# Attention a: turned probabilities of four or two heads in one PSUM bank, and the first head's own block turned with the second's

## The chip, the cores and the metric

One NeuronCore of a Trainium2 chip runs the whole program. The metric is device time in microseconds, the median of several executions. PE is the matmul engine (TensorE), DVE the vector engine, ACT the scalar engine, POOL the GpSimd engine.

## The reference

Four layers run one after the other on x of shape 4 x 512 x 512, each behind a layer norm and with a residual: attention a, a feed-forward layer with ternary weights, attention b, and the same feed-forward layer again. The change lies in attention a alone:

```python
q, k, v = h @ Wq, h @ Wk, h @ Wv          # 16 query heads, 4 key heads, head size 128, 512 tokens
qs, ks = softmax(q), softmax(k)            # over the head dimension, for the linear part
gl = log_sigmoid(k) / 16
S = S * exp(g_t) + k_t v_t^T;  o_t = q_t S          # gated linear attention, token by token
scores = rotary(q) @ rotary(k)^T * 128**-0.5        # causal softmax attention
attn = softmax(where(causal, scores, min));  y = attn @ v
out = (0.5 * y + 0.5 * o_gla) @ Wo
```

## The kernel before

Attention a is worked off in 64 steps. A step `s` stands for one key head (`s // 16`), one of the four sequences and one block of 128 tokens, `c = s % TPB` with `TPB` = 4. It handles the four query heads `h` = 0 to 3 that share the key head. Block `c` sees `c` past blocks and itself, so a step with c = 0 has no past block, and one with c = 3 has three. (In the tables `r = (s + 5) % 4` stands for work done once per sequence: r = 1, 2, 3, 0 go with c = 0, 1, 2, 3.) Matmul operands are kept as a high part and a low part (`_hi`, `_lo`), so each product is three matmuls.

Each engine has its program written out by hand in the loop `for s in STEPS`, and engines wait for each other by semaphores; each engine works its own list strictly in order. In step `s` the PE list is, shortened: turn (transpose) the queries of step s + 1 (L805); `turn_probs(s, 0)`; half of the query projection of step s + 2 (six matmuls of 512 columns, the first half of `project_q`); `turn_probs(s, 1)`; the other half; `turn_probs(s, 2)`; the scores of step s + 1 for heads 0 and 1; `turn_probs(s, 3)`; the state's matmuls; the output projection of step s - 1; the turned gated queries (L813); the scores for heads 2 and 3; the keys' work; `linear(s + 1)`; and `weigh_values(s)`.

`turn_probs(s, h)` on PE does two things. It turns head h's probabilities for the c past blocks into a bank of PSUM (L844); ACT copies them out as the high part (L1045, into `aa_pt_hi`) and DVE then subtracts to give the low part (L1235, into `aa_pt_lo`). And it turns head h's own block, the one on the diagonal (L848), into bank 7 (`b_d`), where it overwrites the product of the linear part, once DVE has taken that product out (L1227, `aa_lin`, semaphore `s_lnm`). `add_diag` on DVE (L1241) adds the two when all four heads are turned. `weigh_values(s)` at the step's end multiplies all of it with v.

The turned things share two banks, `b_t`, used in turn. The list `turned` holds their order, and the use at place i has to wait until the use at place i - 2 has been emptied:

```python
        def t_bank(*key):
            return b_t[t_turn[key] % 2]
            kind, *when = turned[t_turn[key] - 2] if t_turn[key] >= 2 else ("q", -1)
```

`("q", s + 1)` are the turned queries, emptied by ACT L1026 and then DVE L1205 (`aa_qt_lo`); `("g", s + 1)` the turned gated queries, emptied by DVE L1210 (`aa_qgt_lo`); `("c", k)` the decays (DVE L1159); `("k", k, 0)` and `("k", k, 1)` the turned keys (DVE L1185, and L1189, `aa_kgt_lo`); `("n", tile)` a turned layer-norm tile in the first 9 steps. So in a step with c > 0 the list reads q, p0, p1, p2, p3, g: p1 goes into the bank that q used and waits for DVE L1205.

Around them DVE also does the row maxima of the scores (L1215, `aa_mx`), which release ACT's exponentials (L1037), which release the reciprocal of the row sums (L1221, `aa_ri`); ahead of the first row maxima stands `aa_qmx` (L1142).

Of the kernel before, what the change touches and what calls it, by code (L numbers as in the profile page):

```python
# [14 lines left out]
P = 128  # L15
# [433 lines left out]
def attention_a_phase(nc, g, a, x_in, xt_dram):  # L449
# [6 lines left out]
    with ExitStack() as ctx:  # L456
# [36 lines left out]

        steps = [(s,) for s in range(S)]
# [10 lines left out]
        for s in STEPS:  # L505
# [4 lines left out]
            turned += [("p", s, h) for h in range(GRP)] if has(s) and s % TPB > 0 else []  # L510
# [26 lines left out]
        s_sc, s_tp, s_tpd = tally("sc", pairs), tally("tp", [x for x in heads if x[0] % TPB > 0]), tally("tpd", heads)  # L537
# [6 lines left out]
        s_pthi, s_plo = (tally(n, [x for x in heads if x[0] % TPB > 0]) for n in ("pthi", "plo"))  # L544
# [74 lines left out]
        with nc.Block() as block:  # L619
# [127 lines left out]
            def _(pe):  # L747
# [89 lines left out]
                def turn_probs(s, h):  # L837
                    c = s % TPB
                    pe.wait_ge(s_norm.sem, s_norm.at(s, h))
                    if c > 0:  # L840
                        bank = t_bank("p", s, h)
                        pe.wait_ge(*t_free("p", s, h))
                        for j in range(c):
                            ins = pe.transpose(bank[:, j * P:(j + 1) * P], prob[:, h, j * P:(j + 1) * P], g.ident[:, :])  # L844
                        ins.then_inc(s_tp.sem)
                    if h == 0:
                        pe.wait_ge(s_lnm.sem, s_lnm.at(s))
                    pe.transpose(b_d[:, h * P:(h + 1) * P], prob[:, h, c * P:(c + 1) * P], g.ident[:, :]).then_inc(s_tpd.sem)  # L848
# [88 lines left out]
            def _(ac):  # L937
# [102 lines left out]
                def turn_probs(s, h):  # L1040
                    c = s % TPB
                    if c > 0:
                        dst = pt[0][:, :].rearrange("p (j h t) -> p j h t", j=TPB, h=GRP)[:, 0:c, h, :]
                        ac.wait_ge(s_tp.sem, s_tp.at(s, h))
                        ac.activation(dst, t_bank("p", s, h)[:, 0:c * P].rearrange("p (j t) -> p j t", j=c),  # L1045
                                      ACT.Copy).then_inc(s_pthi.sem)
# [85 lines left out]
            def _(ve):  # L1132
# [97 lines left out]
                def turn_probs(s, h):  # L1230
                    c = s % TPB
                    if c > 0:
                        dst = [x[:, :].rearrange("p (j h t) -> p j h t", j=TPB, h=GRP)[:, 0:c, h, :] for x in pt]
                        ve.wait_ge(s_pthi.sem, s_pthi.at(s, h))
                        ve.tensor_tensor(dst[1], t_bank("p", s, h)[:, 0:c * P].rearrange("p (j t) -> p j t", j=c), f32(dst[0]),  # L1235
# [695 lines left out]
```

## Time and profile before

| | |
|---|---|
| median of 3 runs | 2993.76 us (2992.19 to 2995.3) |
| the profiled execution, its own time | 2988.31 us |
| its span, first to last instruction | 2986.1 us |
| its granted PE clock, mean | 0.968 of 2.4 GHz |
| PE busy over the span | 2775.6 us (93%) |
| DVE, ACT, POOL busy | 1879.9, 1384.5, 710.1 us |
| attention a, first to last turned queries | 49 to 1065 us of the span |

The profile comes from one execution. A matmul's end is modelled and reaches past the start of the next one, so PE looks busy a little longer than it is: in a full stream the starts of two 512-column matmuls lie 0.23 us apart at the full clock, though each is given 0.39 us. The hole that a wait leaves is read from starts.

### The profile page before, as it was taken

The page shows a single profiled execution, that of the slowest core. Times are in us where ns is not written, and L with a number is a line of the kernel's source. Part 1 is how long each engine was busy: PE and PEld are TensorE (multiplying, and loading weights), DVE is VectorE, ACT ScalarE, POOL GpSimd, SP SyncE. Part 2 cuts the span into 40 slices and gives each one's busy share as a digit, 9 for nine tenths or more (in the row PEclk, how much of TensorE's full clock was granted, in tenths as well). Part 3 has the DMA queues.
Part 4 walks back from the last instruction along what each step waited for, and adds up shares of the span by engine and source line. Part 5 has one row for each costly group of instructions (what it writes and reads, how often), then busy time and mean ns, then how long its engine had stood idle before and what let it go on. Part 6 is the DMA issues. An engine that isn't in the chain of part 4 may idle for free. (4 is left out here: it accounts for less than half of the span.)

```text
span 2986.1 us, 44588 instructions
## 1 busy us (share of the span) xinstructions
PE 2775.6 (93%) x15405; PEld 2353.0 (79%) x15405; DVE 1879.9 (63%) x3808; ACT 1384.5 (46%) x3375; POOL 710.1 (24%) x660
## 2 busy tenths in 40 slices
PE   6899999999999957999599999999999999998999
PEld 5788788888788845887477888888888888886887
DVE  6777777677777656432466666666666666665432
ACT  4566666566666545321334444444444444443321
POOL 2446555555555520000302101010101010000000
PEclk8999999999999986999799999999999999999999
DMA  4122212222221132000203102020202020003000
GB/s 168 67 90 89 77 59 78 85 72 85 75 75 61 40 117 117 1 1 5 63 1 71 36 12 46 3 55 1 57 1 57 1 57 1 1 1 117 15 18 25
DMA packets 73005, 149.44 MB, mean 50 GB/s; under 512 B 6304, under 2 KB 39632, under 8 KB 72528
## 3 DMA queue, kind: packets, MB, share of 16 engines
q1 hardware_dynamic: 72784, 146.59, 15.6%
q8 instruction: 127, 2.08, 0.3%
q14 instruction: 94, 0.77, 0.1%
HBM read 125.33 MB, written 21.23 MB: 49 GB/s over the span
## 5 line engine op out<-in xcount | busy, mean ns | idle before, releaser
L1653 ACT ACTIVATE ab_prob<-psum,ab_ng 128x512 f32<-128x512 f32 x256 | 176.3, 689 | 220.3 <-DVE ab_ng L1747 216.9
L1659 ACT ACTIVATE ab_pt_hi<-psum 128x512 fp32r<-128x512 f32 x256 | 139.6, 596 | 187.9 <-PE psum L1539 187.5
L84 PE MATMUL psum<-ab_xt_hi,ab_w_hi 128*128 128x512 f32 x512 | 205.3, 401 | 10.5 <-DVE ab_xt_lo L149 4.5
L1474 POOL TENSOR_TENSOR ab_w_lo<-ab_w_raw,ab_w_hi 128x1024 fp32r<-128x1024 f32 x16 | 40.2, 2514 | 735.0 <-ACT ab_w_hi L1629 735.0
L84 PE MATMUL psum<-ab_xt_hi,ab_w_lo 128*128 128x512 f32 x512 | 204.5, 399 | 0.0
L84 PE MATMUL psum<-ab_xt_lo,ab_w_hi 128*128 128x512 f32 x512 | 203.1, 397 | 0.0
L709 POOL TENSOR_SCALAR aa_prob<-aa_prob,aa_ri 128x128 f32<-128x128 f32 (+3 forms) x256 | 138.6, 554 | 260.9 <-DVE aa_ri L1221 260.9
L1470 POOL TENSOR_TENSOR ab_w_raw<-ab_w_raw,ab_w_sc 128x1024 f32<-128x1024 f32 x32 | 76.8, 2401 | 518.5 <-DMA ab_w_sc<-in_wq_scales 346.6
L1761 DVE TENSOR_TENSOR ab_pt_lo<-psum,ab_pt_hi 128x512 fp32r<-128x512 f32 x256 | 164.5, 683 | 48.6 <-ACT ab_pt_hi L1659 48.4
L84 PE MATMUL psum<-aa_wq_hi,aa_xs 128*128 128x512 f32 x512 | 194.5, 425 | 0.0
L1744 DVE TENSOR_REDUCE ab_mx<-psum 128x1 f32<-128x512 f32 x256 | 175.8, 687 | 1.4 <-PE psum L84 1.1
L1037 ACT ACTIVATE aa_prob<-psum,aa_mx 128x128 f32<-128x128 f32 (+3 forms) x256 | 132.5, 523 | 94.4 <-DVE aa_mx L1215 94.0
L84 PE MATMUL psum<-ab_w_hi,ab_xt_hi 128*128 128x256 f32 x512 | 147.3, 288 | 13.9 <-POOL ab_w_lo L1474 9.6
L84 PE MATMUL psum<-ab_pt_hi,ab_v_hi 128*128 128x256 f32 x512 | 149.0, 291 | 8.3 <-DVE ab_pt_lo L1761 8.2
L84 PE MATMUL psum<-ab_w_lo,ab_xt_hi 128*128 128x256 f32 x512 | 146.9, 287 | 0.0
L84 PE MATMUL psum<-ab_w_hi,ab_xt_lo 128*128 128x256 f32 x512 | 146.7, 287 | 0.0
L1755 DVE TENSOR_SCALAR ab_prob<-ab_prob,ab_ri 128x512 f32<-128x512 f32 x256 | 139.7, 546 | 9.0
L84 PE MATMUL psum<-ab_pt_lo,ab_v_hi 128*128 128x256 f32 x512 | 144.5, 282 | 0.0
L84 PE MATMUL psum<-ab_pt_hi,ab_v_lo 128*128 128x256 f32 x512 | 144.1, 281 | 0.0
L1777 DVE TENSOR_TENSOR g_x_res<-g_x_res,psum 128x512 f32<-128x512 f32 x128 | 88.0, 688 | 84.4 <-PE psum L84 83.8
L84 PE MATMUL psum<-ffn_xt_hi,wt_a 128*128 128x512 f32 x352 | 139.4, 396 | 1.4 <-DVE ffn_xt_lo L149 1.4
L84 PE MATMUL psum<-ffn_xt_hi,wt_b 128*128 128x512 f32 x352 | 139.4, 396 | 1.4 <-DVE ffn_xt_lo L149 1.4
(250 smaller groups left out, 8721.7 us busy)
## 6 DMA issues: line engine op xcount, KB each, us to landing
aa_xs<-xt_dram SPq DMA_DIRECT2D x112, 512.0 KB, 3.9
w_dram<-wt_a SPq DMA_DIRECT2D x1, 8448.0 KB, 23.4
xt_dram<-aa_xs SPq DMA_DIRECT2D x16, 512.0 KB, 2.9
wt_b<-w_dram SPq DMA_DIRECT2D x9, 768.0 KB, 10.2
qz_raw<-in_w SPq DMA_DIRECT2D x2, 2816.0 KB, 18.6
aa_stage<-in_Wo SPq DMA_DIRECT2D x16, 256.0 KB, 2.6
ab_w_raw<-in_wq_codes SPq DMA_DIRECT2D x8, 512.0 KB, 4.0
ab_w_sc<-in_wq_scales SPq DMA_DIRECT2D x32, 128.0 KB, 6.1
```

The costliest lines, as they stand in the source:

```text
L84: ins = pe.matmul(out, lhs, rhs, start=fresh and n == 0, stop=n == len(terms) - 1, skip_group_check=True)
L709: po.tensor_scalar(prob[:, h, 0:wide(n)], prob[:, h, 0:wide(n)], ri[:, h:h + 1], 1.0, ALU.mult, ALU.mult).then_inc(s_norm.sem)
L1037: ac.activation(prob[:, h, 0:wide(n)], b_sc[:, h % 2, 0:wide(n)], ACT.Exp, bias=mx[:, h:h + 1], accum_out=rs[:, h:h + 1]).then_inc(s_exp.sem)
L1470: po.tensor_tensor(w_raw[:, n, :], w_raw[:, n, :], w_sc[:, :], ALU.mult).then_inc(s_mul.sem)
L1474: po.tensor_tensor(w2[1][:, n, :], w_raw[:, n, :], f32(w2[0][:, n, :]), ALU.subtract).then_inc(s_wlo_vo.sem)
L1653: ac.activation(prob[:, t % 2, :], b_sc[t % 2][:, :], ACT.Exp, bias=ng[:, t:t + 1], scale=SCALE, accum_out=rs[:, t:t + 1]).then_inc(s_exp.sem)
L1659: ac.activation(pt[0][:, :, t * P:(t + 1) * P], b_t[t % 2][:, :].rearrange("p (j t) -> p j t", j=TPB), ACT.Copy).then_inc(s_thi.sem)
L1744: ve.reduce_max(mx[:, t:t + 1], b_sc[t % 2][:, :], AX_X).then_inc(s_mx.sem)
L1755: ve.tensor_scalar(prob[:, t % 2, :], prob[:, t % 2, :], ri[:, t:t + 1], None, ALU.mult).then_inc(s_norm.sem)
L1761: ve.tensor_tensor(pt[1][:, :, toks], b_t[t % 2][:, :].rearrange("p (j t) -> p j t", j=TPB), f32(pt[0][:, :, toks]), ALU.subtract).then_in ...
L1777: ve.tensor_tensor(x, x, bank(use)[:, :], ALU.add).then_inc(s_pj.sem)
```

## The change

A chunk with one past block (c = 1) turns that block of all four heads into one bank, and ACT and DVE each empty it with one instruction of 128 x 512 behind the fourth head; a chunk with two past blocks (c = 2) does the same for pairs of heads, behind the second and the fourth. A chunk with three past blocks is left as it is. The first head's own block is not turned in `turn_probs(s, 0)` any more but in `turn_probs(s, 1)`, in front of the second head's, and the wait for `s_lnm` moves there with it. With fewer uses of the two banks, the list `turned` reads q, p3, g, c for c = 1 and q, p1, p3, g, k0, k1 for c = 2.

```diff
+        def share(s):
+            return (0, 4, 2, 1)[s % TPB]
+        def fills(s, h):
+            return share(s) > 0 and h % share(s) == share(s) - 1
...
-            turned += [("p", s, h) for h in range(GRP)] if has(s) and s % TPB > 0 else []
+            turned += [("p", s, h) for h in range(GRP) if fills(s, h)] if has(s) else []
...
                 def turn_probs(s, h):
                     c = s % TPB
-                    pe.wait_ge(s_norm.sem, s_norm.at(s, h))
+                    if c > 0 or h > 0:
+                        pe.wait_ge(s_norm.sem, s_norm.at(s, h))
                     if c > 0:
-                        bank = t_bank("p", s, h)
-                        pe.wait_ge(*t_free("p", s, h))
+                        first = h - h % share(s)
+                        full = first + share(s) - 1
+                        bank = t_bank("p", s, full)
+                        if h == first:
+                            pe.wait_ge(*t_free("p", s, full))
                         for j in range(c):
-                            ins = pe.transpose(bank[:, j * P:(j + 1) * P], prob[:, h, j * P:(j + 1) * P], g.ident[:, :])
-                        ins.then_inc(s_tp.sem)
-                    if h == 0:
+                            col = (j * share(s) + h - first) * P
+                            ins = pe.transpose(bank[:, col:col + P], prob[:, h, j * P:(j + 1) * P], g.ident[:, :])
+                        if h == full:
+                            ins.then_inc(s_tp.sem)
+
+                    if h == 1:
                         pe.wait_ge(s_lnm.sem, s_lnm.at(s))
-                    pe.transpose(b_d[:, h * P:(h + 1) * P], prob[:, h, c * P:(c + 1) * P], g.ident[:, :]).then_inc(s_tpd.sem)
+                    for y in {0: (), 1: (0, 1)}.get(h, (h,)):
+                        pe.transpose(b_d[:, y * P:(y + 1) * P], prob[:, y, c * P:(c + 1) * P],
+                                     g.ident[:, :]).then_inc(s_tpd.sem)
...
                 def turn_probs(s, h):
-                    c = s % TPB
-                    if c > 0:
-                        dst = pt[0][:, :].rearrange("p (j h t) -> p j h t", j=TPB, h=GRP)[:, 0:c, h, :]
+                    c, w = s % TPB, share(s)
+                    if fills(s, h):
+                        dst = pt[0][:, :].rearrange("p (j n) -> p j n", j=TPB)[:, 0:c, (h + 1 - w) * P:(h + 1) * P]
                         ac.wait_ge(s_tp.sem, s_tp.at(s, h))
-                        ac.activation(dst, t_bank("p", s, h)[:, 0:c * P].rearrange("p (j t) -> p j t", j=c),
+                        ac.activation(dst, t_bank("p", s, h)[:, 0:c * w * P].rearrange("p (j n) -> p j n", j=c),
                                       ACT.Copy).then_inc(s_pthi.sem)
```

The same is done in DVE's `turn_probs`, and the tallies `s_tp`, `s_pthi` and `s_plo` count only the heads that fill a bank.

On DVE, in step 29 (c = 1), from the low part of the turned queries on, before the change (`aa_pt_lo` is the low part of the turned probabilities, `aa_wq_lo` a piece of weights that only some steps split):

```order
L1205 SCALAR_TENSOR_TENSOR aa_qt_lo<-psum,aa_qt_hi 128x512
L1221 RECIPROCAL aa_ri<-aa_rs 128x2
L1261 SCALAR_TENSOR_TENSOR aa_o_lo<-psum,aa_o_hi 128x512
L1235 TENSOR_TENSOR aa_pt_lo<-psum,aa_pt_hi 128x128
L1152 SCALAR_TENSOR_TENSOR aa_gl<-aa_raw_k,aa_gl 128x512
L1148 TENSOR_REDUCE aa_kmx<-aa_raw_k 128x4
L1235 TENSOR_TENSOR aa_pt_lo<-psum,aa_pt_hi 128x128
L1142 TENSOR_REDUCE aa_qmx<-aa_raw_q 128x4
L1136 TENSOR_TENSOR aa_wq_lo<-aa_stage,aa_wq_hi 128x512
L1235 TENSOR_TENSOR aa_pt_lo<-psum,aa_pt_hi 128x128
L1215 TENSOR_REDUCE aa_mx<-psum 128x2
L1235 TENSOR_TENSOR aa_pt_lo<-psum,aa_pt_hi 128x128
```

and the same stretch of DVE's list after it, one row further, to the addition of the own blocks:

```order
L1222 SCALAR_TENSOR_TENSOR aa_qt_lo<-psum,aa_qt_hi 128x512
L1238 RECIPROCAL aa_ri<-aa_rs 128x2
L1278 SCALAR_TENSOR_TENSOR aa_o_lo<-psum,aa_o_hi 128x512
L1169 SCALAR_TENSOR_TENSOR aa_gl<-aa_raw_k,aa_gl 128x512
L1165 TENSOR_REDUCE aa_kmx<-aa_raw_k 128x4
L1159 TENSOR_REDUCE aa_qmx<-aa_raw_q 128x4
L1153 TENSOR_TENSOR aa_wq_lo<-aa_stage,aa_wq_hi 128x512
L1232 TENSOR_REDUCE aa_mx<-psum 128x2
L1252 TENSOR_TENSOR aa_pt_lo<-psum,aa_pt_hi 128x512
L1258 TENSOR_TENSOR aa_lin<-psum,aa_lin 128x512
```

Four short rows are one long row, and it stands between the row maxima and the addition; three of the four rows that it replaces stood ahead of the maxima.

On PE, in step 30 (c = 2), the start of the step before the change (L805 turns the queries, L844 past blocks, L848 the own block, `aa_wq` rows the query projection):

```order
L805 MATMUL psum<-g_ident,aa_rot 128x128 x4
L844 MATMUL psum<-g_ident,aa_prob 128x128 x2
L848 MATMUL psum<-g_ident,aa_prob 128x128
L84 MATMUL psum<-aa_wq_hi,aa_xs 128x512
L84 MATMUL psum<-aa_wq_lo,aa_xs 128x512
L84 MATMUL psum<-aa_wq_hi,aa_xs 128x512 x2
L84 MATMUL psum<-aa_wq_lo,aa_xs 128x512
L84 MATMUL psum<-aa_wq_hi,aa_xs 128x512
L844 MATMUL psum<-g_ident,aa_prob 128x128 x2
L848 MATMUL psum<-g_ident,aa_prob 128x128
```

and after it:

```order
L813 MATMUL psum<-g_ident,aa_rot 128x128 x4
L857 MATMUL psum<-g_ident,aa_prob 128x128 x2
L84 MATMUL psum<-aa_wq_hi,aa_xs 128x512
L84 MATMUL psum<-aa_wq_lo,aa_xs 128x512
L84 MATMUL psum<-aa_wq_hi,aa_xs 128x512 x2
L84 MATMUL psum<-aa_wq_lo,aa_xs 128x512
L84 MATMUL psum<-aa_wq_hi,aa_xs 128x512
L857 MATMUL psum<-g_ident,aa_prob 128x128 x2
L864 MATMUL psum<-g_ident,aa_prob 128x128 x2
```

The first head's own block (L848, now L864) has moved behind six matmuls of the query projection; the number of PE instructions is the same.

## Rows read from the trace of the kernel before

**Rows 1.** The page: granted PE clock in tenths, 40 slices of the span

```profile
PEclk8999999999999986999799999999999999999999
```

**Rows 2.** Steps 29, 30: us, then busy (instructions) of PE, PEld, DVE, ACT, POOL, clock, DMA

```profile
542.22:557.73 15.51, 14.78 (x83) 12.44 (x81) 13.15 (x27) 11.50 (x36) 11.40 (x11) 1.00 0.37 134
557.73:575.51 17.78, 16.53 (x87) 13.00 (x86) 15.98 (x34) 11.70 (x33) 9.97 (x10) 1.00 0.21 59
```

**Rows 3.** Waits of PE, 55 to 1100 us: us in total, times, longest

```profile
PE psum L844 <- DVE aa_qt_lo L1205: 23.9, 32, 1.5
PE psum L848 <- DVE aa_lin L1227: 13.2, 8, 7.1
```

**Rows 4.** Waits of PE in steps 16 to 31, 336.09 to 594.41 us

```profile
PE psum L844 <- DVE aa_qt_lo L1205: 6.8, 9, 1.5
PE psum L844 <- DVE aa_kgt_lo L1189: 2.3, 4, 0.6
PE psum L848 <- DVE aa_lin L1227: 1.9, 2, 1.0
PE psum L84 <- DVE aa_qgt_lo L1210: 0.9, 2, 0.5
```

**Rows 5.** One of them: waits of PE in step 31 (c = 3)

```profile
PE psum L844 <- DVE aa_qt_lo L1205: 0.9, 1, 0.9
```

**Rows 6.** Timeline of PE, step 29's second head, then step 30's first

```profile
544.13 0.40 PE L84 MATMUL psum<-aa_wq_hi,aa_xs 128*128 128x512 f32 x1
544.88 0.30 PE L844 MATMUL psum<-g_ident,aa_prob 128*128 128x128 f32 x1 [0.36 <-DVE aa_qt_lo L1205]
...
559.94 0.33 PE L848 MATMUL psum<-g_ident,aa_prob 128*128 128x128 f32 x1 [0.91 <-DVE aa_lin L1227]
```

**Rows 7.** Waits of PE in steps 0 and 1, 62.09 to 101.26 us

```profile
PE psum L848 <- DVE aa_lin L1227: 7.6, 2, 7.1
```

**Rows 8.** Waits of PE in the last steps, 1051.9 to 1092 us

```profile
PE psum L844 <- DVE aa_qt_lo L1205: 1.2, 1, 1.2
```

**Rows 9.** Timeline of DVE in step 29 (c = 1)

```profile
544.05 0.69 DVE L1205 SCALAR_TENSOR_TENSOR aa_qt_lo<-psum,aa_qt_hi 128x512 fp32r<-128x512 f32 x1
544.65 0.15 DVE L1221 RECIPROCAL aa_ri<-aa_rs 128x2 f32<-128x2 f32 x1
...
547.56 0.69 DVE L1142 TENSOR_REDUCE aa_qmx<-aa_raw_q 128x4 f32<-128x512 f32 x1 [0.39 <-ACT aa_raw_q L957]
...
549.09 0.94 DVE L1215 TENSOR_REDUCE aa_mx<-psum 128x2 f32<-128x768 f32 x1
549.95 0.28 DVE L1235 TENSOR_TENSOR aa_pt_lo<-psum,aa_pt_hi 128x128 fp32r<-128x128 f32 x1
550.15 0.68 DVE L1241 TENSOR_TENSOR aa_lin<-psum,aa_lin 128x512 f32<-128x512 f32 x1
551.33 0.17 DVE L1221 RECIPROCAL aa_ri<-aa_rs 128x2 f32<-128x2 f32 x1 [0.50 <-ACT aa_prob L1037]
```

**Rows 10.** Timeline of DVE in step 30 (c = 2)

```profile
565.70 1.23 DVE L1215 TENSOR_REDUCE aa_mx<-psum 128x2 f32<-128x1024 f32 x1 [0.25 <-PE psum L84]
566.84 0.41 DVE L1235 TENSOR_TENSOR aa_pt_lo<-psum,aa_pt_hi 128x256 fp32r<-128x256 f32 x1
567.17 0.68 DVE L1241 TENSOR_TENSOR aa_lin<-psum,aa_lin 128x512 f32<-128x512 f32 x1
568.43 0.17 DVE L1221 RECIPROCAL aa_ri<-aa_rs 128x2 f32<-128x2 f32 x1 [0.58 <-ACT aa_prob L1037]
```

**Rows 11.** Timeline of DVE in step 18 (c = 2)

```profile
371.76 0.69 DVE L1142 TENSOR_REDUCE aa_qmx<-aa_raw_q 128x4 f32<-128x512 f32 x1 [1.04 <-ACT aa_raw_q L957]
```

**Rows 12.** Lines, 55 to 1100 us: ... xcount | busy us, mean ns | idle before

```profile
L1235 DVE TENSOR_TENSOR aa_pt_lo<-psum,aa_pt_hi 128x128 fp32r<-128x128 f32 x64 | 17.8, 279 | 0.0
L1045 ACT ACTIVATE aa_pt_hi<-psum 128x128 fp32r<-128x128 f32 x64 | 17.3, 276 | 14.6 <-PE psum L844 14.4
```

**Rows 13.** Timeline of ACT in step 29 (c = 1)

```profile
550.06 0.58 ACT L1037 ACTIVATE aa_prob<-psum,aa_mx 128x384 f32<-128x384 f32 x1 [1.51 <-DVE aa_mx L1215]
```

More of the change, by code:

```diff
@@ L536, in attention_a_phase @@
         s_int, s_u = tally("int", past), tally("u", open_)
-        s_sc, s_tp, s_tpd = tally("sc", pairs), tally("tp", [x for x in heads if x[0] % TPB > 0]), tally("tpd", heads)
+        s_sc, s_tp, s_tpd = tally("sc", pairs), tally("tp", [x for x in heads if fills(*x)]), tally("tpd", heads)
         s_qraw, s_qthi, s_qgthi, s_dhi, s_ohi = (tally(n, steps) for n in ("qraw", "qthi", "qgthi", "dhi", "ohi"))
@@ L543, in attention_a_phase @@
         s_qexp, s_exp = tally("qexp", heads), tally("exp", heads)
-        s_pthi, s_plo = (tally(n, [x for x in heads if x[0] % TPB > 0]) for n in ("pthi", "plo"))
+        s_pthi, s_plo = (tally(n, [x for x in heads if fills(*x)]) for n in ("pthi", "plo"))
         s_shi, s_slo = tally("shi", past), tally("slo", past)
@@ L1230, in turn_probs @@
                 def turn_probs(s, h):
-                    c = s % TPB
-                    if c > 0:
-                        dst = [x[:, :].rearrange("p (j h t) -> p j h t", j=TPB, h=GRP)[:, 0:c, h, :] for x in pt]
+                    c, w = s % TPB, share(s)
+                    if fills(s, h):
+                        dst = [x[:, :].rearrange("p (j n) -> p j n", j=TPB)[:, 0:c, (h + 1 - w) * P:(h + 1) * P] for x in pt]
                         ve.wait_ge(s_pthi.sem, s_pthi.at(s, h))
-                        ve.tensor_tensor(dst[1], t_bank("p", s, h)[:, 0:c * P].rearrange("p (j t) -> p j t", j=c), f32(dst[0]),
+                        ve.tensor_tensor(dst[1], t_bank("p", s, h)[:, 0:c * w * P].rearrange("p (j n) -> p j n", j=c), f32(dst[0]),
                                          ALU.subtract).then_inc(s_plo.sem)
```

## The prediction

> **What bounds the kernel now.** I read the page first: over attention a, which fills slices 1 to 14 of the span, the granted clock is at its full level but for the beginning [rows 1], so its time is PE's own work plus the holes in it. The stretches of two steps show the rest: in step 29 PE is busy 14.78 of 15.51 us and in step 30 16.53 of 17.78, and no other engine is full; but DVE, with 13.15 and 15.98 us, is near enough to it to matter [rows 2]. So only what removes PE's holes counts, and the question is who makes them. PE's waits over attention a have two large entries in the lines that the change touches: the second head's turn waits for the bank that the queries used, 23.9 us in 32 waits, and the first head's own block waits for `aa_lin`, 13.2 us in 8 [rows 3].
>
> A wait printed this way is too small, as a matmul's modelled end covers part of the hole. Where the queries' bank is waited for, two starts lie 0.75 us apart instead of 0.23, a hole of 0.52, and 0.36 is printed [rows 6]. I add 0.16 us for each wait.
>
> **The change, part by part.** I take the third set of 16 steps (16 to 31), which the sets behind it repeat, and then the odd ends.
>
> *The bank of the queries.* For c = 1 and c = 2 the second head does not need the queries' bank any more: for c = 1 all heads sit in the bank that the gated queries of the step before used, for c = 2 the queries' bank comes to the third head, behind six more matmuls. For c = 3 nothing changes. Of the set's 9 waits with 6.8 us [rows 4], c = 3 has four: 0.9 us in three of the steps [rows 5] and the longest one, 1.5, in the fourth [rows 4], 4.2 in all. That leaves 5 waits with 2.6 us, or 3.4 with the 0.16 for each, that go.
>
> *The first head's own block.* It moves behind six matmuls of 512 columns, 6 x 0.23 = 1.4 us. The waits for `aa_lin` are 1.9 us in 2 [rows 4], holes of 1.1 us each, shorter than 1.4; both vanish: 2.2 us. Other work of PE fills the time, as the six matmuls need nothing of this step. If they were not there to cover it, the 2.2 us would stay.
>
> *What a set could give* is then 3.4 + 2.2 = 5.6 us. In all: sets 2 to 4 give 3 x 5.6 = 16.8, of which the last one lacks some 0.7 where no next weights are split but has a hole of 1.2 + 0.2 us in its last steps [rows 8]. The first set is not in its rhythm. It has some holes of the same kind; I take 4 us. Its 7.1 us in step 1 [rows 7] are no gain of 7.1: PE waits there for a chain that starts with a transfer and comes back behind the six matmuls. Full gain: 16.8 + 0.7 + 4 = 21.5 us.
>
> *DVE's and ACT's own time.* A short subtraction takes 279 ns and a short copy 276 [rows 12], one of 512 columns 0.69 us [rows 9]. But DVE starts its next instruction before the last one's end: 0.20 us behind a short one (549.95 to 550.15) and 0.60 behind a long one (544.05 to 544.65) [rows 9]; 0.33 behind one of 256 columns (566.84 to 567.17) [rows 10]. So c = 1 gives back 4 x 0.20 - 0.60 = 0.20 us and c = 2 gives 4 x 0.33 - 2 x 0.60 = 0.12: 0.32 per four steps, 5 us over 64 steps if DVE were the bound. More important is where it lies. For c = 1, three of the four short ones stood ahead of the first row maxima, so these can start 0.6 us earlier as far as DVE goes; two of them stood ahead of `aa_qmx`, which has an idle 0.39 us ahead of it [rows 9] for ACT, and ACT waits there for a DVE result behind only one of them. I count 0.4. For c = 2 one of 0.60 replaces three of 0.33: 0.4 us, beside an idle 0.25 ahead of the maxima [rows 10].
>
> The Trainium skill, VectorE: DVE Perf Modes, section The TRN2 errata, gives a PSUM-source instruction 120 cycles and one per element at 0.96 GHz: 258 ns for 128 elements, 658 ns for 512, four short ones for one long one saving 0.37 us. The durations above agree within 8%, but the spacing does not: the trace's saving is 0.20. By the page's figures an estimate of DVE's relief would be 10 us where the rows give 5.
>
> *What comes back.* PE has a hole at the start of each c = 3: the first head waits for `aa_kgt_lo` (2.3 us in 4) [rows 4], the end of a chain on DVE that begins at the reciprocal of c = 2 [rows 10], behind exponentials and maxima. If PE gets ahead of DVE by more than DVE gets ahead too, that hole grows by the rest. For c = 1 there is a similar hole at the end of the step, for `aa_qgt_lo`, in 2 steps of the set [rows 4]. So per four steps I let PE's gain through up to what DVE follows. Steps 17 to 19: c = 1 gives back all but 0.4; c = 2 gives its hole of 1.1, and DVE follows, as it has 1.04 us idle in that step [rows 11]: 1.5. Steps 21 to 23: a hole of 0.5, DVE has the 0.4 and more: 0.5. Steps 25 to 27: 1.2 possible (0.5 and 0.7), 1.1 taken. Steps 29 to 31: 0.5 + 1.1 possible; the first maxima of c = 2 come 0.4 earlier from c = 1, 0.4 from the instructions and 0.25 from the idle time, some 1.1 to 1.2: I take 1.2. Sum: 1.5 + 0.5 + 1.1 + 1.2 = 4.3 us per set instead of 5.6. That is 8.6 for two sets, 3.8 for the last and 4 for the first: 16.4 us, say 16.5. The part of the 4 us that the first set's late start would hold back I put at nothing, as I cannot read it; between 1 and 6 is possible, the upper end if PE's six matmuls at step 1 are saved whole.
>
> *What is added.* One late long evacuation for c = 1. On ACT it is covered by 1.51 us idle ahead of the exponentials [rows 13]. On DVE it stands between the maxima and the reciprocal and is 0.60 - 0.20 = 0.40 us longer there; for c = 2 it is 0.60 - 0.33 = 0.27. The idle time ahead of the reciprocal is 0.50 and 0.58 [rows 9, 10], so both are hidden behind ACT's exponentials. Without this cover it is 0.67 us per four steps, 10.7 in all. `weigh_values`, which needs the results, is the last work of the step, which ends at 557.73 [rows 2]; the long subtraction would end near 550.6.
>
> **Sum.** The profiled execution took 2988.31 us, 5.4 below the median of 2993.76. 2988.3 - 16.5 = 2971.8 there; against the median 2977.3. I give 2977.
>
> **The rivals.**
>
> *All of it comes through.* DVE follows PE wholly, as its chain is released by PE's scores [rows 10], and the start saves its matmuls: 21.5 us and up to 4 more, 2968 to 2972. For it: idle time on DVE in each step. Against it: step 30, where DVE is busy 15.98 of 17.78 us [rows 2].
>
> *Most comes back at c = 3.* If DVE's chain in c = 2 is the real bound, PE only waits longer for `aa_kgt_lo`. What is left is 0 to 0.4 us per four steps and the end, 0 to 7 us: 2987 to 2994. For it: this wait is there in all four c = 3 steps of the set [rows 4]. Against it: the idle times of 0.25 and 0.58 us in this same chain [rows 10].
>
> *The late evacuation, slower.* Before, ACT and DVE emptied heads 0 to 2 while PE turned the next; now for c = 1 nothing is emptied before the fourth head. If ACT's exponentials come earlier by more than some 0.1 us (c = 1) relative to DVE, the slack of 0.50 no longer covers 0.40, and the whole chain from the reciprocal to `aa_kgt_lo` is late; with all PE gains turned into longer waits there, it costs up to 10.7 us: 3004. It decides from where the idle time ahead of the reciprocal falls to nothing. Against it: the reciprocal waits for the exponentials, which wait for the maxima on DVE itself, so the two move together.
> The Trainium skill, Perfetto Trace Analysis, section Optimizing Tensor Performance, says that independent groups should rotate through different PSUM banks so that emptying one overlaps the next. By this rule the change goes the wrong way, and it would be this rival; the trace so far shows the rotation itself as the wait [rows 4], so I give it little.
>
> *It does nothing.* The second head could wait just as long for its own probabilities from POOL. No wait for POOL is among PE's [rows 3, 4], so this is small: 2992 to 2995.
>
> **How the numbers follow.** Forecast (gain 11 to 20 us) 0.55; all comes through 0.14; most comes back 0.22; slower 0.05; nothing 0.04. A difference under 0.2%, 6 us, is what a measurement of this kernel can't tell from none. Most of the case "comes back" (0.13) lies under 6 us: faster 0.55 + 0.14 + 0.09 = 0.78, same 0.13 + 0.04 = 0.17, slower 0.05. The range leaves out the slower case, nothing, and half of what comes back, and the far end of a whole gain: 2968 to 2989.
>
> **What the profile after would show.** Right: PE's waits for `aa_qt_lo` at the turn of past blocks fall from 9 to 4 in a set, all in c = 3, and those for `aa_lin` are gone but for step 1; steps with c = 1 and c = 2 are some 0.4 to 1.2 us shorter, those with c = 0 as long as before; the waits for `aa_kgt_lo` grow by 0.1 to 0.4 each; idle time stays ahead of the reciprocal. Wrong: if `aa_kgt_lo` grows by 1 us, DVE was the bound; if an idle 0 ahead of the reciprocal shows, the late evacuation matters. A shift of POOL's instructions against DVE's, with which some DVE rows get longer, could move a few tenths per step either way, and I have not priced it.

## The result and the profile after

The changed kernel takes 2976.17 us (median of 5 runs, 2970.97 to 2979.33); the kernel before took 2993.76 in the same session (5 runs). The ratio is 0.9942, 95% interval 0.9931 to 0.9952: 17.6 us faster, where 16.8 were forecast against the median. The profiled execution took 2970.97 us, 17.3 less than the one before.

The page of the changed kernel, its head, busy times and granted clock:

```profile
span 2968.7 us, 44348 instructions
PE 2764.4 (93%) x15405; PEld 2349.7 (79%) x15405; DVE 1872.0 (63%) x3728; ACT 1380.5 (47%) x3295; POOL 723.2 (24%) x660
PEclk8999999999999977999799999999999999999999
```

DVE and ACT each have 80 instructions less. PE does the same work; its busy time is 11 us less. A matmul's modelled end reaches into each wait and there are fewer of them, which may be part of it. The granted clock over attention a reads as in [rows 1] in tenths; over the first 16 steps alone it is 0.97 before and 0.99 after.

PE's waits over attention a, 55 to 1090 us (us in total, times, longest), the answer to [rows 3]:

```profile
PE psum L857 <- DVE aa_qt_lo L1222: 14.8, 13, 1.6
...
PE psum L857 <- DVE aa_kgt_lo L1206: 7.4, 13, 0.6
PE psum L84 <- DVE aa_qgt_lo L1227: 4.2, 6, 0.9
...
PE psum L864 <- DVE aa_lin L1244: 3.6, 1, 3.6
PE psum L857 <- POOL aa_prob L717: 3.3, 5, 1.5
...
PE psum L84 <- DVE aa_wq_lo L1153: 1.9, 3, 0.6
```

32 waits for `aa_qt_lo` have become 13, 8 for `aa_lin` one. `aa_kgt_lo` stands at 7.4 as before. Two new names are `aa_wq_lo` and POOL's `aa_prob`, the head's own probabilities, and `aa_qgt_lo` has grown. The same view for steps 16 to 31, 328.39 to 582.57 us, against [rows 4]:

```profile
PE psum L857 <- DVE aa_qt_lo L1222: 4.7, 4, 1.6
PE psum L857 <- DVE aa_kgt_lo L1206: 2.3, 4, 0.6
PE psum L84 <- DVE aa_qgt_lo L1227: 1.4, 2, 0.9
PE psum L84 <- DVE aa_wq_lo L1153: 0.6, 1, 0.6
...
PE psum L857 <- POOL aa_prob L717: 0.2, 1, 0.2
```

Printed waits went from 11.9 [rows 4] to 9.0 in the first four lines of each, and with 0.16 for each of the 6 waits that are gone, 3.9 us. The set itself, before and then after (length, then busy times; PE, PEld, DVE, ACT, POOL, clock, DMA):

```profile
336.09:594.41 258.32, 246.01 (x1433) 208.33 (x1432) 187.94 (x394) 159.34 (x494) 143.43 (x148) 1.00 0.23 76
```

```profile
328.39:582.57 254.18, 244.22 (x1433) 208.63 (x1432) 186.07 (x374) 158.06 (x474) 146.97 (x148) 1.00 0.23 77
```

4.1 us. Steps 29, 30 and 31, the first two against [rows 2]:

```profile
531.26:546.24 14.98, 14.46 (x83) 12.51 (x82) 12.92 (x24) 11.21 (x33) 11.75 (x11) 1.00 0.37 137
546.24:563.59 17.35, 16.26 (x88) 12.96 (x86) 15.75 (x32) 11.49 (x31) 10.55 (x10) 1.00 0.21 61
563.59:582.57 18.98, 17.42 (x106) 14.89 (x107) 12.03 (x27) 9.19 (x30) 8.53 (x9) 1.00 0.21 66
```

The lengths of single steps, from the start of one's turned queries to that of the next, in us:

| step (c) | 17 (1) | 18 (2) | 19 (3) | 21 (1) | 22 (2) | 25 (1) | 26 (2) | 29 (1) | 30 (2) | 31 (3) |
|---|---|---|---|---|---|---|---|---|---|---|
| before | 16.39 | 17.01 | 18.90 | 14.96 | 15.79 | 14.93 | 16.50 | 15.51 | 17.78 | 18.90 |
| after | 15.87 | 15.80 | 19.02 | 14.29 | 15.79 | 14.29 | 15.92 | 14.98 | 17.35 | 18.98 |

Steps with c = 0 took 13.32 and take 13.30. In all, step 0 starts 1.2 us earlier, which is before anything that the change touches (among all kernels below its start spreads by 2.2 us). The first 16 steps gave 6.5 us, the next two sets 4.1 and 4.3, steps 48 to 61 2.7, and what follows in attention a 0.2: 19.0 us where the next stage begins (1106.8 us before, 1087.8 after). Of these 17.3 were left at the end of the span.

DVE in step 29, against [rows 9] (start, us, engine, line, idle time before):

```profile
537.55 0.94 DVE L1232 TENSOR_REDUCE aa_mx<-psum 128x2 f32<-128x768 f32 x1
538.42 0.68 DVE L1252 TENSOR_TENSOR aa_pt_lo<-psum,aa_pt_hi 128x512 fp32r<-128x512 f32 x1
539.01 0.68 DVE L1258 TENSOR_TENSOR aa_lin<-psum,aa_lin 128x512 f32<-128x512 f32 x1
539.80 0.17 DVE L1238 RECIPROCAL aa_ri<-aa_rs 128x2 f32<-128x2 f32 x1
```

The reciprocal starts 0.79 us after the addition, 0.60 of which is the addition's own spacing and part of the rest idle; by its modelled end 0.11 us are left of the 0.50. In step 30, against [rows 10]:

```profile
556.51 0.17 DVE L1238 RECIPROCAL aa_ri<-aa_rs 128x2 f32<-128x2 f32 x1 [0.32 <-ACT aa_prob L1054]
```

0.32 of 0.58 is left. So the late long subtraction is still covered in both, and in c = 1 by a tenth of a microsecond.

### The profile page after: what moved, and what is told of

Its sections match the earlier page's. It is cut to its first block and busy times, and to the rows that moved or that the text cites. A ratio compares the mean times of both kernels' runs of the same rounds, so it can differ in the third digit from the quotient of the medians.

```text
span 2968.7 us, 44348 instructions
## 1 busy us (share of the span) xinstructions
PE 2764.4 (93%) x15405; PEld 2349.7 (79%) x15405; DVE 1872.0 (63%) x3728; ACT 1380.5 (47%) x3295; POOL 723.2 (24%) x660
## 5 line engine op out<-in xcount | busy, mean ns | idle before, releaser
L717 POOL TENSOR_SCALAR aa_prob<-aa_prob,aa_ri 128x128 f32<-128x128 f32 (+3 forms) x256 | 149.7, 597 | 254.4 <-DVE aa_ri L1238 254.3
```

Of the source, the lines that this page charges most:

```text
L717: po.tensor_scalar(prob[:, h, 0:wide(n)], prob[:, h, 0:wide(n)], ri[:, h:h + 1], 1.0, ALU.mult, ALU.mult).then_inc(s_norm.sem)
```

## The experiments

Each is an edit of the changed kernel. The medians of one kernel move by up to 7 us from session to session (the kernel before had 2992.9, 2996.3 and 2989.7 in the three below; each ratio in the table is against the kernel before of the same session). A good part comes from behind attention a: from the first turned tile of the feed-forward layer to the end, where all programs are the same, the profiled executions took 1828.9 (before), 1830.8 (after) and up to 1835.9 us. From step 16 on, a step of the same kind mostly repeats to 0.02 us within a kernel, and to 0.07 between kernels that have the same program for it. There are exceptions: step 46 of c2_alone took 18.40 us where its step 30 took 17.19 (DVE's row for `aa_wq_lo` took 1.86 us there instead of 0.69), and in some kernels the clock fell. So the verdicts below rest on the lengths of steps and of the set of steps 16 to 31. Each length comes from one execution. The sets, in us (steps 16 to 31, 32 to 47, 48 to 61):

| kernel | median | ratio, 95% interval | 0 to 15 | 16 to 31 | 32 to 47 | 48 to 61 |
|---|---|---|---|---|---|---|
| before | 2993.76 | | 274.0 | 258.3 | 258.3 | 212.4 |
| changed | 2976.17 | 0.9931 to 0.9952 | 267.5 | 254.2 | 254.0 | 209.7 |
| own_block_alone | 2993.57 | 0.999 to 1.001 | 274.4 | 258.4 | 258.3 | 212.4 |
| sharing_alone | 2978.93 | 0.9941 to 0.9971 | 269.3 | 254.3 | 254.1 | 209.7 |
| c1_alone | 2984.11 | 0.9941 to 0.9968 | 269.5 | 254.8 | 256.6 | 211.4 |
| c2_alone | 2984.79 | 0.9949 to 0.9977 | 269.1 | 256.5 | 257.6 | 212.1 |
| short_pieces | 2981.64 | 0.9946 to 0.9972 | 269.1 | 254.5 | 256.1 | 211.0 |
| short_dve | 2977.96 | 0.9946 to 0.9976 | 266.3 | 254.5 | 256.1 | 211.0 |
| short_act | 2976.64 | 0.9945 to 0.9972 | 265.9 | 254.0 | 253.8 | 211.2 |
| twice_late | 2985.91 | 0.9966 to 0.9986 | 269.3 | 256.2 | 257.1 | 212.0 |
| own_c12 | 2976.04 | 0.992 to 0.9945 | 267.8 | 253.6 | 253.4 | 209.3 |
| c3_order | 2959.54 | 0.9864 to 0.9891 | 267.3 | 248.0 | 247.9 | 205.1 |

### The own block moved, no bank shared

```diff
-            return (0, 4, 2, 1)[s % TPB]
+            return (0, 1, 1, 1)[s % TPB]
```

> Theory W: the gain is PE's two removed holes, the wait for the queries' bank and the wait of the first own block; engine time plays a small part. Theory D: the gain is the time of the 80 short instructions saved on DVE and on ACT. Here only the first head's own block moves to the second head's turn; all banks and copies are as before. W: the holes for aa_lin go (2.2 us in a set of 16 steps), but the second head still waits for aa_qt_lo, which takes back some 0.4 of it in one step of a set, and all of it in step 1: gain 5 to 7 us, 2987 to 2989. D: no instruction is saved, so no gain, 2994.

It gave nothing in sum. PE's waits in its steps 16 to 31, against [rows 4]:

```profile
PE psum L857 <- DVE aa_qt_lo L1222: 9.0, 11, 1.6
PE psum L857 <- DVE aa_kgt_lo L1206: 2.3, 4, 0.6
PE psum L84 <- DVE aa_qgt_lo L1227: 0.7, 2, 0.4
PE psum L84 <- DVE aa_wq_lo L1153: 0.4, 1, 0.4
```

The 1.9 us for `aa_lin` are gone, and 2.2 more stand at `aa_qt_lo`, 0.4 at `aa_wq_lo`. Step 30 shows the move: it was 17.78 us with a hole of 1.07 at the first head's own block; now it is 17.82 with a hole at the second head's bank and one at the second half of the query projection. The first of them in PE's timeline:

```profile
560.29 0.40 PE L84 MATMUL psum<-aa_wq_hi,aa_xs 128*128 128x512 f32 x1
561.23 0.41 PE L857 MATMUL psum<-g_ident,aa_prob 128*128 128x128 f32 x2 [0.54 <-DVE aa_qt_lo L1222]
```

DVE empties things in the order `aa_lin`, `aa_qt_lo`, ..., `aa_wq_lo`. A PE that no longer waits for the first arrives earlier at the next and waits there. In step 18, the other one with a hole for `aa_lin` (1.15 us), that took back a third only: a hole of 0.43 us opened at the second head, and the step went from 17.01 to 16.23. These 0.78 us are then lost elsewhere. For c = 1 and c = 3 the own block's turn used to fill 0.11 us of the wait for `aa_qt_lo`; behind the wait, it makes most of these steps 0.11 us longer (step 21: 14.96 to 15.07, step 23: 18.90 to 19.01), and step 22 loses 0.09. My theory of 2.2 us per set for this half falls.

### Banks shared, the own block at its old place

```diff
-                    if c > 0 or h > 0:
-                        pe.wait_ge(s_norm.sem, s_norm.at(s, h))
+                    pe.wait_ge(s_norm.sem, s_norm.at(s, h))
...
-                    if h == 1:
+                    if h == 0:
                         pe.wait_ge(s_lnm.sem, s_lnm.at(s))
-                    for y in {0: (), 1: (0, 1)}.get(h, (h,)):
+                    for y in (h,):
```

> Only the banks and copies are shared (c = 1: four heads, c = 2: pairs); the first head's own block is turned at its old place. W: the five waits for aa_qt_lo in a set go, 3.4 us, of which 2.4 to 2.8 come through; the waits for aa_lin stay: gain 8 to 11 us, 2983 to 2986, and with the other half alone it adds up to about the whole. D: the whole gain of 17.6 us is here, 2976.

All of the gain from step 16 on is here; 1.8 us of the first 16 steps are not. By the medians it is 14.0 us faster than the kernel before of its session, between what the two theories said. Steps 21 and 25 show the bank by itself: in the kernel before each had one hole, 0.55 and 0.54 us at the second head's bank, and with the hole gone they take 14.40 and 14.39 us, 0.56 and 0.54 less. PE's waits in its steps 16 to 31 (its lines stand one higher):

```profile
PE psum L856 <- DVE aa_qt_lo L1221: 4.2, 4, 1.5
PE psum L856 <- DVE aa_kgt_lo L1205: 2.3, 4, 0.6
PE psum L84 <- DVE aa_qgt_lo L1226: 1.2, 2, 0.9
PE psum L863 <- DVE aa_lin L1243: 0.9, 1, 0.9
```

One of the two waits for `aa_lin`, that of step 18, vanished though nothing was done to it (step 18 takes 15.90 us); that of step 30 stays, and the step takes 17.66 us. So beside the sharing the move of the own block is worth 0.31 us in step 30 and 0.11 in each of steps 18, 21 and 25, and loses about 0.12 in each step with c = 3: 0.1 us in a set. The sharing is what counts.

### Sharing for c = 1 alone, and for c = 2 alone

```diff
-            return (0, 4, 2, 1)[s % TPB]
+            return (0, 4, 1, 1)[s % TPB]
```

and `(0, 1, 2, 1)` in the other.

> As the changed kernel, but pairs are not shared for c = 2: there each head has its own use of the banks and its own copies, as before. Theory B (bank order): the holes of c = 1 go (0.5 to 0.7 us a step) and with DVE ahead by 0.2 to 0.4 some of the holes in c = 2; those for aa_qt_lo at the second head of c = 2 stay and grow: gain 8 to 12 us, 2982 to 2986. Theory D (time of the instructions): 0.20 of the 0.32 us saved per four steps are here, so 10 to 12 us too, but with holes before aa_qt_lo no larger than before in c = 2.

> As the changed kernel, but the four heads are not shared for c = 1. Theory B: c = 1 keeps its holes of 0.7 us ahead of the second head (0.73 as in the run with only the own block moved), c = 2 loses its own (1.1, 0.7 and 0.4 in three of four steps of a set): gain 5 to 8 us, 2986 to 2989. With the former run it adds up to 15 to 18 us. Theory D: 0.12 of 0.32, gain 4 to 6 us.

In steps 16 to 31 they give 3.5 and 1.9 us, over steps 0 to 61 10.6 and 7.6. By the medians the second gains 11.5 us, more than the 5 to 8 expected. `aa_qt_lo` in the first and in the second:

```profile
PE psum L857 <- DVE aa_qt_lo L1222: 5.2, 5, 1.6
```

```profile
PE psum L857 <- DVE aa_qt_lo L1222: 7.7, 8, 1.6
```

Eight waits are the four of c = 3 and the four of c = 1, so c = 1 has a hole in each step when it doesn't share, and c = 2 in one only. The two parts don't add up: 5.3 us apart, 4.1 together. Step 26 (c = 2) shows one reason. It went from 16.50 to 15.92 us, and either part alone does as much (15.87 and 15.78). Ahead of `aa_qt_lo` in DVE's list stands there a piece of split weights, `aa_wkv_lo`. In the kernel before and in the changed one:

```profile
493.27 1.74 DVE L1136 TENSOR_TENSOR aa_wkv_lo<-aa_stage,aa_wkv_hi 128x512 fp32r<-128x512 f32 x1 [0.27 <-ACT aa_wkv_hi L950]
```

```profile
482.82 0.69 DVE L1153 TENSOR_TENSOR aa_wkv_lo<-aa_stage,aa_wkv_hi 128x512 fp32r<-128x512 f32 x1
```

It takes 0.69 us in c1_alone and sharing_alone too, and 1.75 to 1.78 in own_block_alone and c2_alone. So in this step the gain comes without a shared bank for c = 2 where that row is short, and with one it comes though the row is long. In each of these kernels a POOL row for `aa_krot` runs at the same time, 1.2 us of it beside the long row and 0.6 beside the short one; why the row's length changes is not tested.

With c = 1 alone, the sets from step 32 on gave much less; the granted clock is part of it, as the next experiments show.

### The late evacuation in short pieces

The banks are shared, but DVE and ACT empty them with four (c = 1) or two (c = 2) instructions, all behind the last head: on both engines (short_pieces), on DVE alone, on ACT alone. For DVE:

```diff
                         ve.wait_ge(s_pthi.sem, s_pthi.at(s, h))
-                        ve.tensor_tensor(dst[1], t_bank("p", s, h)[:, 0:c * w * P].rearrange("p (j n) -> p j n", j=c), f32(dst[0]),
-                                         ALU.subtract).then_inc(s_plo.sem)
+                        bank = t_bank("p", s, h)[:, 0:c * w * P].rearrange("p (j n) -> p j n", j=c)
+                        for y in range(w):
+                            cols = slice(y * P, (y + 1) * P)
+                            ins = ve.tensor_tensor(dst[1][:, :, cols], bank[:, :, cols], f32(dst[0][:, :, cols]), ALU.subtract)
+                        ins.then_inc(s_plo.sem)
```

> As the changed kernel, but behind the last head ACT and DVE empty the bank in one short instruction for each head, so that the number of their instructions is that of the kernel before and all of them come late. W: DVE spends 0.20 us more in c = 1 at the late place and 0.06 in c = 2, where 0.11 and 0.32 us of idle time stand ahead of the reciprocal: 0 to 2 us slower than the changed kernel, 2976 to 2978. D: the gain is gone, 2990 or more.

> The changed kernel with DVE's late subtraction alone cut into four (c = 1) or two (c = 2) pieces; ACT's copy stays one long instruction. Short pieces on both engines took 2981.6 us, 5.5 more than the changed kernel; in their profiled execution steps 33 and 34, and 49 and 50, were together 1.7 and 1.4 us longer, and a few matmuls there had starts 0.43 us apart instead of 0.23, at a granted clock of 0.95 in steps 33 and 34. Theory D, DVE's list is what the hole for aa_qgt_lo at the end of c = 1 hangs on, so DVE's pieces carry it: steps 17, 29, 33 and 49 are longer than the changed kernel's 15.87, 14.98, 15.85 and 16.19 us by 0.1 to 0.2 us each, and by about 0.8 more where the clock falls; 2979 to 2982 us. Theory A, ACT's pieces carry it: 2975 to 2978 us and steps within 0.05 us of the changed kernel's.

> The changed kernel with ACT's late copy alone cut into four or two pieces; DVE's subtraction stays one long instruction. Theory D (DVE's pieces carry the 5 us): 2975 to 2978 us, steps 17, 29, 33 and 49 within 0.05 us of the changed kernel's. Theory A (the long chain ACT copy, then DVE subtraction, is later by ACT's longer work, 4 x 0.276 instead of about 0.6 us): 2979 to 2982 us, and the steps with c = 1 longer by 0.1 to 0.2 us. If neither alone costs more than 1 us, the 5 us are the clock's, which fell at two places in that one kernel.

DVE's pieces carry it. With them step 17 takes 16.02 us (15.87 in the changed kernel, 15.80 with ACT's pieces), step 29 15.13 (14.98, 14.93), both in the hole for `aa_qgt_lo` at the end of the step. Steps 16 to 31 are 0.36 us longer in all; with ACT's pieces they are 0.16 shorter. Of the 0.36, step 26 alone has 0.28: `aa_wkv_lo` takes 1.78 us there again instead of 0.69. Steps 17 and 29 have 0.30, and step 30 gives 0.16 back. Steps 33 and 34 with DVE's pieces, and then with ACT's (length, busy times, granted clock, DMA):

```profile
596.90:614.15 17.25, 16.01 (x83) 13.19 (x81) 14.58 (x32) 12.49 (x38) 13.00 (x12) 0.92 0.31 108
614.15:630.22 16.07, 16.05 (x87) 13.34 (x86) 13.76 (x29) 9.82 (x26) 8.41 (x9) 0.98 0.10 33
```

```profile
595.19:610.99 15.80, 14.73 (x82) 12.35 (x81) 13.36 (x28) 12.17 (x40) 11.70 (x11) 1.00 0.36 117
610.99:626.77 15.78, 15.73 (x87) 13.03 (x86) 13.86 (x28) 10.42 (x30) 9.75 (x10) 1.00 0.09 34
```

1.74 us lie between them, where step 17 had 0.22. Behind the hole, matmuls run at the lower of the two levels, 1.2 GHz. PE with pieces on both engines, at the end of step 33:

```profile
612.99 0.53 PE L84 MATMUL psum<-aa_qgt_hi,aa_kgt_hi 128*128 128x512 f32 x1 [1.04 <-DVE aa_qgt_lo L1229]
...
613.83 0.39 PE L84 MATMUL psum<-aa_pt_hi,aa_v_hi 128*128 128x512 f32 x1
614.06 0.47 PE L84 MATMUL psum<-aa_pt_lo,aa_v_hi 128*128 128x512 f32 x1
...
614.75 0.63 PE L84 MATMUL psum<-aa_pt_hi,aa_v_hi 128*128 128x512 f32 x1
615.18 0.63 PE L84 MATMUL psum<-aa_pt_lo,aa_v_hi 128*128 128x512 f32 x1
```

Starts 0.23 us apart become 0.43. The changed kernel has no such stretch in steps 16 to 61, nor has the one before. c1_alone has two (steps 33 and 49, 1.4 us each by the count of such starts), short_pieces and short_dve have two at the same steps (0.8 to 1.4 us each), short_act one (step 49, 1.6 us). They are most of why these kernels gain less from step 32 on. In the first 16 steps every kernel has some, the one before 16 such starts (3.2 us) and the changed one 9 (1.8 us). They follow the hole for `aa_qgt_lo`, but its length does not decide: in short_dve it is 1.06 us in steps 17 and 33, and only behind the second did the clock fall; in short_act it is 0.88 to 0.89 in steps 17, 33 and 49, and it fell in the last.

So the 5.5 us of short_pieces are neither theory's alone: DVE's pieces cost 0.36 us per set where the clock stands, and the rest came with the clock and, in the first 16 steps, with their scatter. short_dve's median is only 1.8 us above the changed kernel's and short_act's 0.5, but both stand beside a kernel before that was 4 us faster than in the changed kernel's session, so the medians can't size this.

### Twice the late work

In c = 1 a second subtraction of 512 columns into a buffer of its own stands ahead of the late one, 0.60 us more of DVE's list ahead of the reciprocal.

```diff
+                        if c == 1:
+                            ve.wait_ge(s_pad.sem, s_pad.at(s - TPB))
+                            ve.tensor_tensor(pad[:, :], t_bank("p", s, h)[:, :], f32(dst[0][:, 0, :]),
+                                             ALU.subtract).then_inc(s_pad.sem)
```

> As the changed kernel, but for c = 1 DVE does a second subtraction of 512 columns (into an unused tile) just ahead of the late one: 0.60 us more between the row maxima and the reciprocal of the row sums. If the idle time ahead of the reciprocal (0.11 us left in the changed kernel) is all that covered the late evacuation, 0.49 us per c = 1 step are late, and where a chain of DVE bounds PE behind it the time grows by as much: 4 to 8 us slower than the changed kernel, 2980 to 2984. If the place is harmless, as DVE is not full, under 1 us slower.

It is 9.7 us slower than the changed kernel by the medians, 9.2 by the sum of steps 0 to 61, more than either theory said. Of these, 4.4 us are matmuls at 1.2 GHz at steps 13, 29 and 49; the 4.8 that are left lie in the 4 to 8 us expected. Another 1.4 are one wait in step 42 that step 26 does not have. Steps 21 and 25 still take 14.29 us, so where no weights are split 0.60 us more are free. In steps 17 and 29, which also split weights on DVE (`aa_wo_lo`, `aa_wq_lo`), the hole for `aa_qgt_lo` is 1.46 instead of 0.90 and 1.08 instead of 0.54: the 0.60 come through almost whole. And in step 29 the clock falls behind it (step 29, with its granted clock, and the end of the hole); step 30 gives 0.9 us of that back.

```profile
534.02:551.07 17.05, 15.98 (x83) 13.64 (x82) 14.26 (x26) 11.23 (x34) 13.69 (x12) 0.90 0.35 120
```

```profile
547.32 0.69 PE L84 MATMUL psum<-aa_qgt_hi,aa_kgt_hi 128*128 128x512 f32 x1 [1.06 <-DVE aa_qgt_lo L1228]
547.80 0.63 PE L84 MATMUL psum<-aa_qgt_lo,aa_kgt_hi 128*128 128x512 f32 x1
548.23 0.63 PE L84 MATMUL psum<-aa_qgt_hi,aa_kgt_lo 128*128 128x512 f32 x1
```

So the rival of the late evacuation has a real mechanism, and the changed kernel is on the right side of it, in step 29 with 0.11 us to spare. The chain that it hits first is the one to `aa_qgt_lo` in the same step, not the one to `aa_kgt_lo`.

### The own block of c = 3 at its old place, then another order of PE's work for c = 3

own_c12 keeps the move for c < 3 alone:

```diff
-                    if h == 1:
+                    if h == (0 if c == 3 else 1):
                         pe.wait_ge(s_lnm.sem, s_lnm.at(s))
-                    for y in {0: (), 1: (0, 1)}.get(h, (h,)):
+                    for y in ({} if c == 3 else {0: (), 1: (0, 1)}).get(h, (h,)):
```

c3_order adds, for c = 3 alone, that half of the query projection goes ahead of each of the first two heads, and each later head goes behind one more piece of work (shortened to the order of the calls; steps with c < 3 keep theirs):

```diff
-                        turn_probs(s, 0)
                         project_q(s + 2, (0, 1))
-                        turn_probs(s, 1)
+                        turn_probs(s, 0)
                         project_q(s + 2, (2, 3))
-                        turn_probs(s, 2)
+                        turn_probs(s, 1)
                         scores(s + 1, (0, 1))
-                        turn_probs(s, 3)
+                        turn_probs(s, 2)
                         carried(s)
+                        turn_probs(s, 3)
```

> As the changed kernel, but for c = 3 the first head's own block is turned at its old place, with the first head. Theory: for c = 3 PE waits for aa_qt_lo at the second head anyway, and the moved block (0.11 us of PE time) was work that filled part of this wait; behind it it adds to the step, 19.01 us against 18.90 before. With it back, each of 15 steps is 0.11 us shorter: 1.7 us faster than the changed kernel, steps of 18.90. Rival: the longer c = 3 comes from DVE being late by the longer evacuations of c = 2, then the steps keep 19.01.

> As own_c12, and for c = 3 PE works the first half of the query projection ahead of the first head, the second half between the first and second head, then the scores of heads 0 and 1, the third head, the carried state's matmuls and the fourth head. Theory B: the two holes that are left in each c = 3, 0.73 us for aa_kgt_lo and 1.16 for aa_qt_lo, lie behind 1.4 us of other work each: 1.4 to 1.8 us less in 13 steps, 12 to 20 us faster than own_c12, 2955 to 2963. Rival: DVE's chain bounds c = 3, and the holes come back at the third and fourth head, which wait for the copies of the first and second: under 4 us faster.

The second head's wait in step 31, in the changed kernel, in own_c12 and, where it stands behind twelve matmuls instead of six, in c3_order:

```profile
567.68 0.52 PE L857 MATMUL psum<-g_ident,aa_prob 128*128 128x128 f32 x3 [1.00 <-DVE aa_qt_lo L1222]
```

```profile
567.71 0.52 PE L857 MATMUL psum<-g_ident,aa_prob 128*128 128x128 f32 x3 [0.88 <-DVE aa_qt_lo L1222]
```

```profile
560.25 0.49 PE L857 MATMUL psum<-g_ident,aa_prob 128*128 128x128 f32 x3
...
562.49 0.52 PE L857 MATMUL psum<-g_ident,aa_prob 128*128 128x128 f32 x3 [0.25 <-DVE aa_qt_lo L1235]
```

own_c12 gets back the 0.12 us per step (18.90 instead of 19.02 in steps 19 and 23), 0.6 us in a set, which no median of these runs can tell from nothing. c3_order takes away the wait for `aa_kgt_lo` as a whole and most of the one for `aa_qt_lo`:

```profile
558.40:575.90 17.50, 17.25 (x106) 14.87 (x107) 11.96 (x27) 8.99 (x30) 8.52 (x9) 1.00 0.23 75
```

18.90 to 17.50 us, with the steps around it unchanged: 5.6 us in a set, and 2959.54 us (4 runs, 2957.53 to 2960.88) in all, ratio 0.9877. It beats the kernel before by 37 us (measured beside it) and the changed one by some 16 (16.5 against own_c12, on the same chip).

## Why the prediction was right, and which of its steps missed

**The time and the sum.** 2977 was forecast, 2976.17 measured, inside the range, and by the mechanism that was taken as the likeliest: the bank of the queries. That it comes this close is luck. The gain is 17.3 us in the profiled executions against 16.5: 1.2 us came ahead of step 0, where nothing was changed, and 2.5 more than forecast in the first set; 0.2 are missing in the two sets from step 16 to 47, 0.9 in the last and 1.7 behind attention a. Inside a set errors cancel too, as the next parts show.

**The bank of the queries** was right in its mechanism: 9 waits in a set became 4, all in c = 3, c = 1 reaches 14.29 us where nothing else is late, and c = 0 changes by 0.02 us only. sharing_alone shows that all of the gain from step 16 on comes with the sharing, and steps 21 and 25 that there it is the hole at the bank. Its size was not right: 3.4 us a set were forecast ahead of what comes back, and sharing_alone keeps 4.1. The hole of 1.15 us for `aa_lin` in step 18 went with it, and that of step 26 can go by the shorter row on DVE alone.

**The first head's own block** was the step that failed. The prediction says of the waits for `aa_lin` "both vanish: 2.2 us" and "Other work of PE fills the time". They did vanish, and the six matmuls filled the time. But in step 30 the next two waits, for results that DVE delivers later in the same order, took all of it back, in step 18 the next one took a third, and the turn that had filled 0.11 us of another wait now lies behind it in most steps with c = 1 and c = 3. Alone the move gives 0.0 us in a set, beside the sharing 0.1. So 2.2 of the 5.6 us were not there to be had. For step 30 this also answers why 0.88 us came in steps 29 to 31 where 1.2 were forecast: a hole of 0.79 us opened in step 30 of the changed kernel at the second half of the query projection:

```profile
550.86 0.50 PE L84 MATMUL psum<-aa_wq_hi,aa_xs 128*128 128x512 f32 x1 [0.63 <-DVE aa_wq_lo L1153]
```

**What comes back.** I let a set keep 4.3 of 5.6 us; it kept 4.1 and 4.3 (1.6, 0.55, 1.04 and 0.88 against 1.5, 0.5, 1.1 and 1.2). The sum of 4.3 was right, but not by its parts: 3.4 and 2.2 less 1.3 were forecast, and sharing_alone and the move beside it gave 4.1 and 0.1. The place was wrong too: the wait for `aa_kgt_lo` did not grow at all (2.3 us in 4, as in [rows 4]). That fits a DVE chain that is released by PE's scores [rows 10] and moves with PE; no run tests it by itself. It came back at `aa_qgt_lo` (0.50 to 0.90 in step 17, 0.39 to 0.54 in step 29, as holes), at `aa_wq_lo`, and as 0.11 us more in each step with c = 3 at `aa_qt_lo` (printed 4.7 us, where 4.2 stayed), where I had said that nothing changes. In step 17 a third of the hole at the bank (1.21 us) also stayed at the same turn under another name: 0.42 us for POOL's `aa_prob`, the head's own probabilities. The rival by which the change does nothing named this wait, and in step 49 it is 0.75 us.

**The first set** gave 6.5 us, where I took 4 between 1 and 6, and was mis-sized: step 0 0.7, step 1 1.8, step 2 1.6, the rest 2.5. In step 1 the wait for `aa_lin` fell from 7.1 us [rows 7] to 3.6, though only half of that came through: waits for a transfer (1.3 us) and for POOL's probabilities (0.7) are new there. Some 1.4 of the 6.5 us are matmuls at 1.2 GHz, of which the changed kernel has fewer in these steps, and no run shows whether the change did that. Here the move of the own block may be worth something, 1.8 us by sharing_alone; but programs that should agree spread from 265.9 to 267.8 us over these steps.

**The last set** gave 2.9 with the end of attention a, where 3.8 were forecast. The hole of "1.2 + 0.2 us in its last steps" [rows 8] was to go. It did, and one for POOL's probabilities took its place, the mechanism of the rival by which the change does nothing (PE's waits, 1033.2 to 1073 us):

```profile
PE psum L857 <- POOL aa_prob L717: 1.5, 1, 1.5
```

19.0 us in all were then gained against 16.5, 1.2 of them ahead of step 0; 1.7 are missing at the end of the span, in layers whose program did not change and whose time differs by up to 7 us between profiled executions. Why these do so stays open.

**DVE's and ACT's own time.** 5 us over 64 steps "if DVE were the bound". It is not in steps 21, 22 and 25, where pieces cost nothing; in a set they cost 0.36 us instead of 1.3, from DVE alone. ACT's short copies cost nothing anywhere in steps 16 to 47. The spacing gave 0.20 us for four short ones against one long one; with the pieces the hole for `aa_qgt_lo` grew from 0.90 to 1.06 in step 17 and from 0.54 to 0.68 in step 29. By the figures of the Trainium skill, VectorE: DVE Perf Modes, section The TRN2 errata, an estimate is 0.37 us. The measured 0.14 to 0.16 us are nearer to the spacing. What the prediction had not priced, a DVE row that gets longer or shorter beside POOL's, came up in step 26 and is worth 0.28 us there in the experiment with pieces.

**The late evacuation.** The idle time left was forecast as 0.10 and 0.31 us and is 0.11 and 0.32. twice_late shows what lies behind it in steps that split weights: 0.60 us more cost 0.5, and the clock may add 1.4. The Trainium skill, Perfetto Trace Analysis, section Optimizing Tensor Performance, advises that independent groups rotate through banks so that emptying one overlaps the next. Here the rotation gave a hole at the bank in every step with one past block (0.75 us in three of a set and 1.56 in the fourth, in c2_alone), and putting four heads into one bank removed it. The rows decide against the rule in this place.

## What to carry to other kernels

When two engines work their lists in order, don't add up the waits that an edit removes. Ask for each what the next wait behind it is, and when its releaser comes; two holes of 1.1 us gave nothing here when only they were removed. A wait for a bank that a rotation causes goes away by sharing the bank, as long as the late, longer emptying has idle time in its own engine's list; read that idle time first. And a wait that stays may be filled by work of the same engine that already stands in the list behind it: for c = 3 that was worth nearly as much as the whole change.

## What was not expected of the hardware

The granted clock fell from 2.4 to 1.2 GHz for four to eight matmuls of 512 columns (0.43 us apart instead of 0.23) behind holes of 0.9 to 1.5 us in steps with c = 1, at steps 33 or 49 in four of the experiments (c1_alone and the three with pieces), and at 13, 29 and 49 in twice_late. It cost 0.8 to 1.6 us each time. In step 17 the same kernels had holes of 0.9 to 1.5 us too, and the clock stood. In step 33 of short_dve, 0.16 us more of hole than in the changed kernel came with 1.2 us of slower matmuls. Whether the longer hole brought them on is not shown: in short_act the clock fell behind a hole of 0.88 us, where the changed kernel's is 0.90. Nor is it shown that a fall belongs to the kernel and not to the one execution that was profiled. What sets steps 33 and 49 apart stays open.

One and the same DVE instruction, the 128x512 subtraction for a piece of weights, takes 0.69 us in some places and up to 1.86 in others, and the place alone does not decide: `aa_wkv_lo` in step 26 has both lengths in different kernels. In step 29 of the changed kernel a row of 1.78 us for `aa_wq_lo` stands right ahead of `aa_qgt_lo`, which PE then waits for.

DVE's instructions of 512 columns from PSUM take 0.68 us and start 0.59 to 0.60 apart, so what counts in its list is the spacing, and the experiment with pieces agrees with it.
